# Small loads at the start, routing steps and a filler moved in a one-core convolution, attention and expert kernel

## The chip, the cores and the metric

One core of a Trainium2 chip runs the kernel. Times are microseconds (us) of the device, from the launch of the program to its end; the trace gives each instruction's start and duration on each engine (PE is TensorE, PEld its weight loads, DVE VectorE, ACT ScalarE, POOL GpSimd, SP SyncE; ACTq and SPq are the issues of transfers by those two). The metric is the median time of an execution.

## The reference

Input x is 4 images of 32 x 32 positions with 256 channels, so four samples of 1024 tokens. All is float32.

```python
theta, phi, g = xf @ W_theta + b_theta, xf @ W_phi + b_phi, xf @ W_g + b_g     # 256 -> 32 each
attn = softmax(einsum('bnf,bmf->bnm', theta, phi))                            # 1024 x 1024 per sample
x = x + (attn @ g) @ W_out + b_out                                            # "the convolution"
t = x as tokens
t = t + nystrom_attention(layernorm(t))   # 8 heads, 128 landmarks, iterative pseudo-inverse (6 steps), w_qkv, w_out, b_out
n = layernorm(t)
probs = softmax(n @ W_gate)               # 16 experts
top_g, top_i = top_k(probs, 2)            # the two best experts of each token, with their gates
t = t + sum over the two of  gate * (gelu(n @ W1[e]) @ W2[e])                  # 256 -> 512 -> 256
```

## The kernel before

Every engine runs a program of its own, written out in order by hand; semaphores tie them. B = 4 samples pass one after another through the convolution and the attention, in tiles of 128 tokens (NT = 8 tiles a sample); then the experts run over 79 blocks of 128 rows, two halves of a double buffer at a time. An engine that waits holds everything behind it in its program.

**Start.** SyncE issues the loads in this order: x of sample 0 in two halves (semaphores `x_first`, `x_loaded`), w_qkv and w_out1 (`raw_w_loaded`), four copies of w_out0, b_out0 and b_out1 spread over the partitions, two stores that clear the cell list (256 KB, and a tail of 0.5 KB that is written as one 4-byte piece from each partition), and W_gate; the last of these counts for `weights_loaded`. ScalarE issues, in turn, the weights and the bias of theta, theta again, g and phi (`tpg_loaded`). TensorE turns x (`turn(-4)`, `turn(-2)`), then runs `awake(7, 5)`, transposes of the identity that nobody reads, waits for `tpg_loaded`, and projects (`project_tpg`); ScalarE and VectorE add the biases as they copy (`tpg_out`, `phi_out`). Then come the first scores, and `prepare(n)`, which turns w_qkv and w_out1. `awake` runs in other places too. GpSimd waits for `weights_loaded` before its first `add_bias`, which makes `xb` = x + b_out0 of the whole sample; VectorE waits for `xb_ready` ahead of its loop over the tiles, and so ahead of `maxima(2)`.

**Loop of the convolution.** In slot s, TensorE does `turn_probs(s)`, `scores(s + 2)`, `values(s - 1)`, `finish(s - 2)`; ScalarE the exponentials and the copies `turned`; VectorE `maxima(s + 2)` (negated row maxima of the scores), `rows0(s - 2)` (the output of a tile out of PSUM, and its mean and variance) and `norm0(s - 3)`, for which GpSimd's `deviation` makes the inverse deviation. GpSimd then adds b_out1 to the tile (L508), and behind the last tile `add_bias` of the next sample (L461). `rows0(t)` needs `finish(t)`; `norm0(t)` needs the deviation.

**End of the loop.** TensorE turns the first four normed tiles in slot 7 (`turn(0)`), fills with `awake(5, 2)` in slot 8, does `values(7)` and `finish(6)`, then `keys(4)`, which needs VectorE's copy `bulk(0)`, and in slot 9 `finish(7)`; then `keys(5)`, `value_rows(12)`, `turn(6)` (needs `norm0(7)`), `value_rows(13)`, in samples 1 to 3 `ranks` (needs `counted`), and `keys(10)`, which needs VectorE's copy `bulk(6)`. VectorE's order is `norm0(7)`, `bulk(4)`, `run_sums(0)`, `bulk(12)`, `bulk(6)`, `run_sums(1)`.

**Routing.** While sample i (1 to 3) passes the convolution, VectorE routes the tokens of sample i - 1 in pieces, `route(s)`, at the end of slot s: s = 3 the two best of each token (`top_two`, L1579, eight instructions), s = 4 and 5 their indices (`index`, L1585), s = 6 `picks`, `keep`, `one_hots`, and s = 7 `either` (L1612) and `counted` (L1619).

L733 is the helper of all transposes, also of the filler; L770 that of all projections, `project_tpg` and `keys`; L921 is `values`, L937 `finish`, L838 `scores` of the convolution, L1482 VectorE's `bulk`, L1656 the norms, L1494 the maxima, L1672 and L1674 the first two instructions of `rows0`.

Of the kernel before, what the change touches and what calls it, by code (L numbers as in the profile page):

```python
# [46 lines left out]
def conv_attn_nystrom_moe_kernel(  # L47
# [5 lines left out]
    NT = N // P  # L53
    TT = T // P
    KC = D // P
    F = w_theta.shape[1]
# [32 lines left out]
    with ExitStack() as ctx:  # L89
        def sb(name, shape, dt=F32):  # L90
            return ctx.enter_context(nc.sbuf_tensor(name, shape, dt))

        def sem(name):
            return ctx.enter_context(nc.semaphore(name))
# [14 lines left out]
        bias_col = sb("bias_col", [P, 1])  # L109
# [18 lines left out]
        kT = part(4, 2).rearrange("p (c n) -> p c n", c=KC)  # L128
# [127 lines left out]
        tpg_loaded = sem("tpg_loaded")  # L256
# [3 lines left out]
        raw_w_loaded = sem("raw_w_loaded")  # L260
# [328 lines left out]
        def _(sp):  # L589
            load_x = lambda j: sp.dma_start(xs, x_dram.rearrange("p (b t) d -> b p t d", t=NT)[j]).then_inc(x_loaded, 16)  # L590
            for first, loaded_part in ((0, x_first), (NT // 2, x_loaded)):
                sp.dma_start(xs[:, first:first + NT // 2], x_dram[:, first:first + NT // 2]).then_inc(loaded_part, 16)

            sp.dma_start(arena[:, RAW:RAW + 6 * D].rearrange("p (r d) -> p r d", d=D),
                         w_qkv.rearrange("(r p) d -> p r d", p=P)).then_inc(raw_w_loaded, 16)
            sp.dma_start(arena[:, RAW + 6 * D:RAW + 8 * D].rearrange("p (r d) -> p r d", d=D),
# [56 lines left out]
            i = B - 1  # L653
# [77 lines left out]
        def transposes(pe, dst_bank, srcs):  # L731
            for n, s in enumerate(srcs):
                mm = pe.transpose(PS[0:s.shape[1], dst_bank, n * P:n * P + s.shape[0]], s, ident[0:s.shape[0], 0:s.shape[0]])  # L733
            return mm

        @block.tensor
        def _(pe):
            pe.wait_ge(ident_ready, 1)

            i = 0  # L740

            def awake(bank, times):

                for n in range(times):
                    transposes(pe, bank, [ident[:]] * 4)
# [12 lines left out]
            def turn(n, src, half, j=None):  # L758

                for c in range(KC):  # L760
                    bulk_free(n + c)
                    if j == B - 1 and n + c in LAST_PREV:
                        last = LAST_PREV[n + c]
                        pe.wait_ge(bulk_act if last % 2 else bulk_dve, (act_count if last % 2 else dve_count)(j, last))
                    srcs = [src[:, 4 * half + t, c * P:(c + 1) * P] for t in range(4)]
                    transposes(pe, unit_bank(n + c, j), srcs).then_inc(bulk_mm, 1)
# [54 lines left out]
            def phi_in(j):  # L821

                pe.wait_ge(tpg_ready, j * 2 + 2)
                pe.wait_ge(phi_ready, j * 2 + 2)
# [33 lines left out]
            turn(-4, xs, 0)  # L858
            pe.wait_ge(x_loaded, 16)
            turn(-2, xs, 1)  # L860
            awake(7, 5)
            pe.wait_ge(tpg_loaded, 16 * 8)
            bulk_done(-3)
            project_tpg(0)
# [5 lines left out]
            def prepare(n):  # L870
                srcs = [raw[:, r, c * P:(c + 1) * P] for r in (2 * n, 2 * n + 1) for c in range(KC)]
                transposes(pe, PREP_BANK[n], srcs).then_inc(prep_mm, 1)

            pe.wait_ge(padded, 1)
            phi_in(0)
            for k in range(2):
                scores(0, k)
            pe.wait_ge(raw_w_loaded, 32)
            for n in range(2):
                prepare(n)  # L880

            for i in range(B):
                def copied(u):
# [3 lines left out]
                def turn_probs(u, k):  # L887
                    if k == 0:
                        pe.wait_ge(s_exp, i * UNITS + u + 1)
                        if u >= 1:  # L890
                            copied(u - 1)
                    mm = transposes(pe, 2 + k, [Pm[:, u % 2, (4 * k + n) * P:(4 * k + n + 1) * P] for n in range(4)])
                    if k == 1:
                        mm.then_inc(t_mm, 1)
# [108 lines left out]
                for s in range(NT + 2):  # L1003
                    for k in range(2):
                        if s < NT:
                            turn_probs(s, k)
                    if s == 2 and i >= 1:
                        gate_turned(i - 1)
                    for k in range(2):
                        if s + 2 < NT:  # L1010
                            scores(s + 2, k)
                    if s == 1:
                        pe.wait_ge(g_ready, i + 1)
                        if i >= 1:

                            bulk_done(23, i - 1)
                    if s == NT:
                        awake(5, 2)
                    if 1 <= s <= NT:
                        values(s - 1)  # L1020
                    if s == 1 and i >= 1:
                        gate(i - 1)
                    if s == 2 and i >= 1:
                        pe.wait_ge(sample_done, i)
                    if s >= 2:
                        finish(s - 2)

                    if s == NT - 1:
                        pe.wait_ge(xn_ready, i * NT + NT // 2)
                        turn(0, xn, 0)  # L1030
                    if s == NT:
                        bulk_done(1)
                        keys(4, 0, 0)
# [258 lines left out]

        @block.scalar
        def _(act):
            c = lambda ap: ap.rearrange("(f o) -> f o", o=1)
            for k, (w, b) in enumerate(((w_theta, b_theta), (w_theta, b_theta), (w_g, b_g), (w_phi, b_phi))):
                act.dma_start(w_tpg[:, :, F * k:F * k + F], w.rearrange("(c p) f -> p c f", p=P)).then_inc(tpg_loaded, 16)
                act.dma_start(bias_col[F * k:F * k + F, :], c(b)).then_inc(tpg_loaded, 16)
            act.wait_ge(padded, 1)
            act.activation(warm[:], small[:, 0:1], ACT.Exp)  # L1300

            i = 0
# [166 lines left out]
        def _(dve):  # L1469
# [4 lines left out]
            i = 0  # L1474

            def bulk(n, dst, scale=None, j=None):
                dve.wait_ge(bulk_mm, mm_count(i if j is None else j, n))
                src = PS[:, unit_bank(n, i if j is None else j), :]
                if scale is not None:
                    cp = dve.tensor_scalar(dst, src, scale, None, ALU.mult)  # L1480
                else:
                    cp = dve.tensor_copy(dst, src)  # L1482
                cp.then_inc(bulk_dve, 1)

            def maxima(u, pass_no=None):
                dve.wait_ge(s_mm, (i if pass_no is None else pass_no) * UNITS + u + 1)
                if u >= 2:
                    dve.wait_ge(s_exp, i * UNITS + u - 1)
                src = PS[:, s_banks(u):s_banks(u) + 2, :].rearrange("p b n -> p (b n)")
                dst = neg_max[:, u % 2, 0:1]  # L1490
                if u >= 2 * NT:

                    src, dst = src.rearrange("p (h m) -> p h m", m=M), neg_max[:, u % 2, :]
                dve.tensor_reduce(dst, src, AX.X, ALU.max, negate=True).then_inc(s_max, 1)  # L1494
# [126 lines left out]
            for i in range(B):  # L1621
# [39 lines left out]
                def norm0(t):  # L1661
                    dve.wait_ge(dev_ready, i * NT + t + 1)
                    norm(x1[:, t, :], t).then_inc(xn_ready, 1)
# [116 lines left out]
                def route(s):  # L1780

                    if s == 3:
                        for t in range(NT):
                            top_two(i, t)
                    elif s in (4, 5):
                        for t in range((s - 4) * NT // 2, (s - 3) * NT // 2):
                            index(i, t)
                    elif s == 6:
                        picks(i)
                        keep(i)  # L1790
                        one_hots(i)
                    elif s == 7:
                        either(i)
                        counted(i)
# [9 lines left out]
                for s in range(NT + 2):  # L1804
                    if s == 0 and i >= 1:
                        bulk(22, xT[:, 0, 512:1024], j=i - 1)
                    if s == 2 and i >= 1:
                        logits_out(i - 1)
                    if s + 2 < NT:
                        maxima(s + 2)  # L1810
                    if s == 1 and i >= 1:
                        gate_out(i - 1)
                    if s >= 2:
                        rows0(s - 2)
                        if s == 3:

                            if i >= 1:
                                dve.wait_ge(xn2_stored, i * (16 * 3))
                        if s >= 3:
                            norm0(s - 3)  # L1820
                    if s == NT - 1:
                        bulk(0, xT[:, 0, 0:512])
                    if i >= 1:
                        route(s)
                def run_sums(half):
                    n = 6 * half
                    dve.wait_ge(bulk_act, act_count(i, n + 1))
# [4 lines left out]
                                                AX.X, ALU.add)  # L1832
                    return ins

                norm0(NT - 1)
                bulk(4, kT[:, 0, 0:512])
                run_sums(0)
                bulk(12, v[:, 0:2, :].rearrange("p t d -> p (t d)"))
                bulk(6, xT[:, 0, 512:1024])
# [331 lines left out]
```

## Time and profile before

| | |
|---|---|
| median of 3 runs | 896.77 us (895.48 to 897.61) |
| profiled execution | 896.08 us, span 894.3 us |
| mean granted TensorE clock | 0.997 |
| busy share of the span | PE 97%, PEld 76%, DVE 59%, ACT 50%, POOL 41% |

The span runs from the first to the last instruction of the profiled execution; its time holds 1.8 us more, around the program. A busy share is a mean over stages with different limits: which engine the others wait for is read stage by stage. Matmuls are pipelined, so a busy PE is not a PE at its peak.

### The profile page before, as it was taken

To read this page: it belongs to the slowest core of one execution; us is meant where nothing else is said; L and a number is where in the kernel's file an instruction comes from. 1 tells how busy PE (TensorE), PEld (TensorE's weight loads), DVE (VectorE), ACT (ScalarE), POOL (GpSimd) and SP (SyncE) were. 2 spreads that over 40 slices of the span, in tenths; PEclk is the share of its full clock that TensorE was granted. 3 is DMA by queue.
4 is the path that set the end of the run, shared out by engine and by line. 5 is a ranking of instruction groups with operands and counts; after the bars stand their busy time and mean duration, and the time that the engine had idled before them with its cause. 6 is when DMAs were issued, how large, how long until landed. Compare 5 with 4: busy or idle time off the path is not lost.

```text
span 894.3 us, 19816 instructions
## 1 busy us (share of the span) xinstructions
PE 868.4 (97%) x6705; PEld 677.4 (76%) x6706; DVE 527.5 (59%) x1537; ACT 447.6 (50%) x1061; POOL 366.1 (41%) x457
## 2 busy tenths in 40 slices
PE   7999999999999999999999999999999999999996
PEld 5566777566777666777766677789999999999995
DVE  4676767787767787776878786755642222222221
ACT  3625367634358553338572536945444444444441
POOL 3240003161222133331313222454777665666765
PEclk9999999999999999999999999999999999999998
DMA  4100000300000210000142005596544443343331
GB/s 130 49 1 1 1 2 25 119 1 2 1 1 1 81 64 1 1 2 2 37 154 95 1 1 70 197 339 172 76 79 76 73 66 60 62 65 62 58 54 12
DMA packets 49774, 51.27 MB, mean 57 GB/s; under 512 B 12832, under 2 KB 42912, under 8 KB 49696
## 3 DMA queue, kind: packets, MB, share of 16 engines
q0 software_dynamic: 16768, 19.01, 13.0%
q1 hardware_dynamic: 30608, 31.11, 11.5%
q8 instruction: 45, 0.74, 0.4%
q10 hardware_dynamic: 2320, 0.14, 0.2%
q14 instruction: 33, 0.27, 0.1%
HBM read 33.13 MB, written 19.06 MB: 58 GB/s over the span
## 4 chain that ended last, share of the span: by engine, by line
PE 82%; DVE 9%; issue 3%; DMA 2%; POOL 2%; ACT 1%; ACTq 0%; POOLq 0%; SPq 0%; DVEq 0%
PE PS L1223 14%; PE PS L1234 14%; PE PS L733 13%; PE PS L1115 8%; PE PS L770 7%; PE PS L849 4%; PE PS L843 4%; PE PS L921 3%; PE PS L942 3%; PE PS L1040 2%; PE PS L838 2%; DVE neg_max L1494 2%; PE PS L926 2%; DMA out_dram<-low,row_of 2%; PE PS L937 1%
## 5 line engine op out<-in xcount | busy, mean ns | idle before, releaser
L2134 DVE TENSOR_SCALAR low<-PS,slot_gate 128x256 f32<-128x256 f32 x79 | 38.2, 484 | 196.8 <-DMA out_dram<-low,row_of 104.7
L1223 PE MATMUL PS<-low 128*128 128x128 f32 x1264 | 154.1, 275 | 0.0
L1494 DVE TENSOR_REDUCE neg_max<-PS 128x1 f32<-128x1024 f32 (+1 forms) x96 | 117.3, 1222 | 58.3 <-PE PS L849 21.6
L1234 PE MATMUL PS<-arena,low 128*128 x632 | 149.4, 380 | 0.2 <-issue 0.2
L1223 PEld LDWEIGHTS PS<-low 128*128 128x128 f32 x1264 | 147.5, 192 | 0.1
L733 PE MATMUL PS<-ident,arena 128*128 128x128 f32 x1008 | 132.3, 275 | 7.1 <-ACT arena L1353 4.6
L1353 ACT COPY arena<-PS 128x1024 f32<-128x1024 f32 x96 | 98.2, 1022 | 79.0 <-PE PS L733 79.0
L733 PEld LDWEIGHTS PS<-ident,arena 128*128 128x128 f32 x1008 | 114.7, 143 | 27.8 <-issue 17.8
L1234 PEld LDWEIGHTS PS<-arena,low 128*128 128x128 f32 x632 | 114.1, 191 | 12.6 <-issue 0.4
L1433 ACT ACTIVATE low<-PS 128x512 f32<-128x512 f32 x79 | 47.2, 597 | 147.0 <-PE PS L1223 147.0
L1340 ACT ACTIVATE arena<-PS,neg_max 128x1024 f32<-128x1024 f32 x64 | 71.6, 1119 | 66.4 <-DVE neg_max L1494 66.1
L466 POOL DMA_INDIRECT cells_scratch<-pick_no,place_i x48 | 46.6, 970 | 135.8 <-DVE place_i L1714 57.6
L1345 ACT ACTIVATE arena<-PS,neg_max 128x128 f32<-128x128 f32 x256 | 89.8, 382 | 19.3 <-DVE neg_max L1494 19.3
L570 POOL DMA_INDIRECT out_dram<-low,row_of x47 | 74.3, 1582 | 43.9 <-SPq L715 29.5
L1424 ACT COPY low<-arena 128x1024 f32 x79 | 82.6, 1046 | 19.1 <-issue 19.1
L489 POOL DMA_INDIRECT xg<-rows_scratch,token_of x79 | 79.1, 1001 | 23.6 <-issue 21.5
L453 POOL TENSOR_SCALAR aggr<-aggr 128x1 f32<-128x1 f32 x64 | 14.8, 231 | 148.2 <-DVE aggr L1653 87.0
L1115 PE MATMUL PS<-arena 128*128 128x256 f32 x320 | 74.4, 386 | 0.0
L1115 PEld LDWEIGHTS PS<-arena 128*128 128x128 f32 x320 | 59.2, 190 | 11.2 <-issue 4.0
L521 POOL COPY inv_spread<-head_inv 128x128 f32<-128x128 f32 x64 | 18.0, 310 | 118.1 <-DVE head_inv L1630 118.1
L568 POOL DMA_INDIRECT out_dram<-low,row_of x32 | 50.9, 1592 | 32.9 <-SPq L715 10.4
L770 PE MATMUL PS<-arena,low 128*128 128x512 f32 x128 | 61.3, 603 | 1.7 <-DMA bias_col<-in_L_conv_b_phi_dram 1.7
(279 smaller groups left out, 1359.8 us busy)
## 6 DMA issues: line engine op xcount, KB each, us to landing
arena<-in_L_ffn_W_dram SPq DMA_DIRECT2D x32, 512.0 KB, 8.9
out_dram<-t SPq DMA_DIRECT2D x4, 1024.0 KB, 8.7
arena<-in_x_dram SPq DMA_DIRECT2D x3, 1024.0 KB, 6.4
rows_scratch<-arena SPq DMA_DIRECT2D x4, 512.0 KB, 3.6
rows_scratch<-arena SPq DMA_DIRECT2D x8, 256.0 KB, 2.6
xg<-rows_scratch,token_of POOLq DMA_INDIRECT x79, 2.9
out_dram<-low,row_of POOLq DMA_INDIRECT x79, 3.8
arena<-in_x_dram SPq DMA_DIRECT2D x2, 512.0 KB, 4.6
```

Source lines behind the costliest of these rows:

```text
L489: pool.indirect_dma_start(xg[:, n % ROWS_IN, :], None, rows, bass.IndirectOffsetOnAxis(ap=token_of[:, n:n + 1], axis=0)).then_inc(xg_loade ...
L570: ins = pool.indirect_dma_start(out_rows, to, y_sb[:, n % 4, :], None, bounds_check=last_row, oob_is_err=False, compute_op=ALU.add)
L733: mm = pe.transpose(PS[0:s.shape[1], dst_bank, n * P:n * P + s.shape[0]], s, ident[0:s.shape[0], 0:s.shape[0]])
L770: mm = pe.matmul(PS[0:m, bank, :], w[c], src[:, c, half * 512:half * 512 + 512], start=c == 0, stop=c == KC - 1)
L1115: mm = pe.matmul(bank[:, o:o + 2 * M], RX[:, g, h, 0, :], RX[:, g, h].rearrange("p r m -> p (r m)"), start=True, stop=True)
L1223: mm = pe.matmul(PS[:, 2 + p, hc * P:(hc + 1) * P], w1_now[:, p, c * H + hc * P:c * H + (hc + 1) * P], xgT[:, p, c, :], start=c == 0, stop ...
L1234: mm = pe.matmul(PS[:, 6 + p, 0:D], hT[:, p, c, :], w2_sb[:, bass.ds(e * (HC * D) + c * D, D)], start=c == 0, stop=c == HC - 1)
L1340: act.activation(Pm[:, u % 2, :], src, ACT.Exp, bias=neg_max[:, u % 2, 0:1], accum_out=row_sum[:, u % NT:u % NT + 1]).then_inc(s_exp, 1)
L1345: ins = act.activation(Pm[:, u % 2, o:o + M], src[:, o:o + M], ACT.Exp, bias=neg_max[:, u % 2, h:h + 1], accum_out=head_sum[:, u % 2, h:h ...
L1353: act.copy(PT[:, u % 2, :], PS[:, 2:4, :].rearrange("p b n -> p (b n)")).then_inc(t_act, 1)
L1424: act.copy(w1_now[:, p, :], w1_sb[:, bass.ds(e * (KC * H), KC * H)]).then_inc(w1_staged, 1)
L1494: dve.tensor_reduce(dst, src, AX.X, ALU.max, negate=True).then_inc(s_max, 1)
```

## The change

- SyncE issues the four bias loads (behind x, ahead of w_qkv); ScalarE issues the four weight loads alone.
- TensorE's filler ahead of the first projection is one group of four transposes and not five groups.
- `prepare(0)` stands ahead of the first scores, `prepare(1)` behind them.
- The filler `awake(5, 2)` in slot 8 of the convolution is gone, in all four samples.
- `route(3)` to `route(6)` stand one slot later, in front of `rows0` and, where the slot has maxima, behind these; `route(7)` (`either`, `counted`) stands behind `norm0(7)`.
- `bulk(4)` stands ahead of `norm0(7)`, in all four samples.

```diff
@@ SyncE
             for first, loaded_part in ((0, x_first), (NT // 2, x_loaded)):
                 sp.dma_start(xs[:, first:first + NT // 2], x_dram[:, first:first + NT // 2]).then_inc(loaded_part, 16)
 
+            for k, b in enumerate((b_theta, b_theta, b_g, b_phi)):
+                sp.dma_start(bias_col[F * k:F * k + F, :], b.rearrange("(f o) -> f o", o=1)).then_inc(tpg_loaded, 16)
             sp.dma_start(arena[:, RAW:RAW + 6 * D].rearrange("p (r d) -> p r d", d=D),
                          w_qkv.rearrange("(r p) d -> p r d", p=P)).then_inc(raw_w_loaded, 16)
@@ TensorE, start
             turn(-2, xs, 1)
-            awake(7, 5)
+            awake(7, 1)
             pe.wait_ge(tpg_loaded, 16 * 8)
...
             pe.wait_ge(padded, 1)
+            pe.wait_ge(raw_w_loaded, 32)
+            prepare(0)
             phi_in(0)
             for k in range(2):
                 scores(0, k)
-            pe.wait_ge(raw_w_loaded, 32)
-            for n in range(2):
-                prepare(n)
+            prepare(1)
@@ TensorE, loop of the convolution
-                    if s == NT:
-                        awake(5, 2)
                     if 1 <= s <= NT:
                         values(s - 1)
@@ ScalarE
-            c = lambda ap: ap.rearrange("(f o) -> f o", o=1)
-            for k, (w, b) in enumerate(((w_theta, b_theta), (w_theta, b_theta), (w_g, b_g), (w_phi, b_phi))):
+            for k, w in enumerate((w_theta, w_theta, w_g, w_phi)):
                 act.dma_start(w_tpg[:, :, F * k:F * k + F], w.rearrange("(c p) f -> p c f", p=P)).then_inc(tpg_loaded, 16)
-                act.dma_start(bias_col[F * k:F * k + F, :], c(b)).then_inc(tpg_loaded, 16)
@@ VectorE, loop of the convolution
                     if s + 2 < NT:
                         maxima(s + 2)
+                    if 1 <= s < NT and i >= 1:
+                        route(s - 1)
                     if s == 1 and i >= 1:
                         gate_out(i - 1)
                     if s >= 2:
...
                     if s == NT - 1:
                         bulk(0, xT[:, 0, 0:512])
-                    if i >= 1:
-                        route(s)
...
+                bulk(4, kT[:, 0, 0:512])
                 norm0(NT - 1)
-                bulk(4, kT[:, 0, 0:512])
+                if i >= 1:
+                    route(NT - 1)
                 run_sums(0)
```

## Rows read from the trace of the kernel before

**Rows 1.** The page's chain that ended last, by engine.

```profile
PE 82%; DVE 9%; issue 3%; DMA 2%; POOL 2%; ACT 1%; ACTq 0%; POOLq 0%; SPq 0%; DVEq 0%
```

**Rows 2.** Timeline of the start: start, duration, engine, line [idle before, releaser].

```profile
7.41 2.35 PE L733 MATMUL PS<-ident 128*128 128x128 f32 x20
...
11.42 3.70 PE L770 MATMUL PS<-arena,low 128*128 128x512 f32 x8 [1.66 <-DMA bias_col<-in_L_conv_b_phi_dram]
...
17.24 1.09 PE L733 MATMUL PS<-ident,arena 128*128 128x128 f32 x8
...
17.84 4.53 POOL L461 TENSOR_TENSOR arena<-arena,low 128x2048 f32<-128x2048 f32 x1 [13.29 <-DMA wgate_sb<-in_L_ffn_W_gate_dram]
...
24.98 1.22 DVE L1494 TENSOR_REDUCE neg_max<-PS 128x1 f32<-128x1024 f32 x1 [1.73 <-PE PS L838]
```

**Rows 3.** Timeline, end of the convolution in sample 0.

```profile
46.55 1.04 PE L733 MATMUL PS<-ident 128*128 128x128 f32 x8
...
47.43 0.68 DVE L1482 COPY arena<-PS 128x512 f32<-128x512 f32 x1
...
48.62 1.88 PE L770 MATMUL PS<-arena,low 128*128 128x512 f32 x4
...
57.26 1.98 PE L770 MATMUL PS<-arena,wk_turned 128*128 128x512 f32 x4 [0.16 <-DVE arena L1482]
```

**Rows 4.** Timeline, end of the convolution in sample 2, VectorE and TensorE.

```profile
319.93 1.13 PE L838 MATMUL PS<-arena 32*128 32x512 f32 x4
...
320.82 0.70 DVE L1579 MAX8 top_now<-logits_now 128x8 f32<-128x16 f32 x8
...
332.25 0.68 DVE L1482 COPY arena<-PS 128x512 f32<-128x512 f32 x1
...
332.85 0.72 DVE L1612 TENSOR_TENSOR both<-oh 128x128 bf16<-128x128 bf16 x1
...
333.37 1.88 PE L770 MATMUL PS<-arena,low 128*128 128x512 f32 x4
...
333.72 0.42 DVE L1619 TENSOR_TENSOR_SCAN cum<-restart,both 128x128 bf16<-128x128 bf16 x1
...
334.06 0.14 DVE L1672 RECIPROCAL row_inv<-row_sum 128x1 f32<-128x1 f32 x1
...
335.09 0.59 PE L937 MATMUL PS<-low 128*128 128x256 f32 x2
...
335.91 0.48 DVE L1674 SCALAR_TENSOR_TENSOR arena<-PS,row_inv,arena 128x256 f32<-128x256 f32 x1
...
338.29 0.81 DVE L1656 TENSOR_SCALAR arena<-arena,aggr 128x256 f32<-128x256 f32 x1 [0.81 <-POOL aggr L454]
...
339.02 0.68 DVE L1482 COPY arena<-PS 128x512 f32<-128x512 f32 x1
...
342.13 1.98 PE L770 MATMUL PS<-arena,wk_turned 128*128 128x512 f32 x4
```

**Rows 5.** DMA issues of 0 to 30: KB each, us to landing.

```profile
bias_col<-in_L_conv_b_phi_dram ACTq DMA_DIRECT2D x1, 0.1 KB, 6.8
cells_scratch<-arena SPq DMA_DIRECT2D x1, 0.5 KB, 10.8
wgate_sb<-in_L_ffn_W_gate_dram SPq DMA_DIRECT2D x1, 16.0 KB, 10.6
```

**Rows 6.** Stretches of the start: busy us by engine (PE, PEld, DVE, ACT, POOL), PEclk, DMA share, GB/s.

```profile
11.00:12.00 1.00, 0.58 (x2) 0.35 (x3) 0.00 (x0) 0.00 (x0) 0.00 (x0) 1.00 0.85 264
12.00:13.00 1.00, 1.00 (x4) 0.52 (x3) 0.00 (x0) 0.00 (x0) 0.00 (x0) 1.00 0.08 5
```

**Rows 7.** Timeline of GpSimd, the same stretch.

```profile
333.07 0.73 POOL L508 TENSOR_TENSOR arena<-arena,low 128x256 f32<-128x256 f32 x1
...
338.22 0.72 POOL L508 TENSOR_TENSOR arena<-arena,low 128x256 f32<-128x256 f32 x1
...
339.86 4.53 POOL L461 TENSOR_TENSOR arena<-arena,low 128x2048 f32<-128x2048 f32 x1
```

## Prediction

> **What bounds the kernel now.** I read the page's chain first: four fifths of the span is TensorE, a tenth VectorE, and the transfers hold 2% [rows 1]. That says only that an edit counts where TensorE is waiting, so the three stretches that the diff touches were read one by one.
>
> The first is the start. On the timeline TensorE has turned x, spins on the identity, and then stands 1.66 us until the bias of phi has landed; the first projection starts at 11.42 [rows 2]. The reader should also see the other late arrival: GpSimd starts the first `add_bias` only at 17.84, released by the load of W_gate, works 4.53 us, and VectorE waits for it ahead of `maxima(2)`, which ran at 24.98, 2.6 us behind the end of `add_bias` [rows 2]. So that second chain is idle cover today, and it is what a faster start runs into.
>
> The second is the end of the convolution in sample 0, the third the same place in samples 1 to 3, where routing is mixed in. In sample 0 TensorE's filler stands directly ahead of work that was ready, and the key projection `keys(10)` waits 0.16 us for VectorE [rows 3]. In sample 2, which I take for 1 and 3 too (their rows repeat it within 0.1 us), TensorE runs without a gap through the filler up to `keys(10)`, and VectorE's row of copies ends just as `keys(10)` starts: two engines tied [rows 4].
>
> **The start.** The eighth load of ScalarE's queue lands 6.8 us after its issue [rows 5], so it was issued near 4.6, some 0.55 us apiece (estimate from those rows). With four loads on ScalarE and the four biases behind two of x on SyncE, the last is issued near 3.3. The upper bound for its landing is the same 6.8 us: 10.1. Below, TensorE itself is the bound: 16 of 20 fillers go, so of 2.35 us from 7.41 only 0.5 stays, and it is free at 7.9 [rows 2]. x, the only large load now ahead of the biases on their queue, has landed before that. I take 8.5, nearer to the lower end because the megabyte of weights no longer stands between.
>
> Behind the projection the order is rigid (evictions, scores, maxima), and half of the 1.09 us of weight transposes, `prepare(0)`, moves into the wait for phi: 0.55 us more [rows 2]. TensorE alone would have `maxima(2)` at 24.98 - (11.42 - 8.5) - 0.55 = 21.5. But `add_bias` ends at 17.84 + 4.53 = 22.37 if W_gate lands as before, so `maxima(2)` comes at 22.4: a gain of **2.55 us**. The loads of the start could land as late as 9.4 without changing that.
>
> Does W_gate land as before? Its issue moves from about 7.2 (17.8 - 10.6) behind four more issues to about 9.3. But in the stretch from 11 to 12 the transfers are still busy (0.85), from 12 to 13 next to nothing moves, and W_gate lands 5.5 us later, right behind the 0.5 KB tail of the cell list, written to memory in four-byte pieces, whose landing takes 10.8 us [rows 5, 6]. An issue at 9.3 is still ahead of that end; the same bytes drain by the same time. So I take 17.8 unchanged. Bounds: the row's 10.6 us kept from the issue gives 19.9, `maxima(2)` at 24.5 and a gain of 0.5; an earlier landing gives at most TensorE's 3.5.
>
> The weights' loads, w_qkv and w_out, also go back by 2 us at the issue; they are needed behind the second projection, near 12, and the data still queue behind x. ScalarE's four issues fewer cost and bring nothing by themselves: its first copy waits for TensorE.
>
> **The end of the convolution, sample 0.** Without the filler (1.04 us, at 46.55) `values(7)` and what follows moves up until `keys(4)`, at 48.62, meets the copy `bulk(0)`, which ends at 47.43 + 0.68 = 48.11: a gain of 0.46. VectorE has its copy `bulk(4)` out of the way earlier, so the 0.16 us of waiting at `keys(10)` goes too [rows 3]. **-0.6 us.**
>
> **Samples 1 to 3**, in sample 2's times [rows 4]. (a) `top_two` used to fill VectorE's wait for `scores(6)`, which end at 319.93 + 1.13 = 321.06; it began at 320.82. With `maxima(6)` ahead of it VectorE waits there, and all behind it slips 0.28 us. (`maxima(7)` comes about 0.3 us earlier, which the transposes behind it take up, and TensorE gives that back at the next wait.) `bulk(0)` goes from 332.25 to 332.53, ends at 333.21, and `keys(4)`, which TensorE could start 0.95 us earlier without the filler, starts at 333.26 and not 333.37: the filler's time becomes a wait of some 0.75 us for `bulk(0)`. (b) `either` and `counted`, 334.06 - 332.85 = 1.21 us, leave the place ahead of `rows0(6)`. What is late next is `rows0(7)`: it needs `finish(7)`, which TensorE has queued behind `keys(4)`, ending at 335.09 + 0.59 - 0.11 = 335.57. So its eviction starts at 335.68 and not 335.91: 0.23 us of the 1.21 are got. (c) `norm0(7)` waits 0.81 us for GpSimd; `bulk(4)`, now at 339.02, a copy of the shape of `bulk(0)`, which holds VectorE for 332.85 - 332.25 = 0.60, fits into that wait: 0.60 got. (d) The 1.21 us come back behind `norm0(7)`, where nothing covers them: `run_sums(0)`, the copies and then `keys(10)` queue behind. Sum: -0.23 - 0.60 + 1.21 = **+0.38 us a sample, +1.15 for three**. TensorE's own path would be earlier there, so VectorE decides. Bounds: nothing, if some cover exists that I don't see, and 1.21 - 0.23 = 0.98 a sample, if `bulk(4)` brings nothing.
>
> The filler's other use would be the granted clock. After 1.66 us of standing TensorE ran at 1.00 [rows 2, 6]; the new waits are shorter, so I put nothing there.
>
> **The sum.** -2.55 - 0.6 + 1.15 = -2.0 us. The profiled execution took 896.08 with a span of 894.3, so it would take 894.1; the median of the runs lies 0.69 above it, and on that scale it is 894.8.
>
> **Rivals.**
>
> *The gain is larger.* W_gate lands earlier, so that TensorE's path decides at the start (-3.5 in place of -2.55), with the rest as above: -3.0, 893.8. Nothing in the rows shows the tail landing faster, but its bytes could start up to a microsecond earlier.
>
> *W_gate goes back with its issue.* By the constant 10.6 us [rows 5] the start gains 0.5 and the whole is -0.5 - 0.6 + 1.15 = 0.05: 896.8. For it speaks that it is issued last; against it that the queue ahead of it was full until 12.
>
> *Splitting brings little*, since all loads still share the same transfer engines. If the last of the eight lands at 10.7, TensorE's path has `maxima(2)` at 24.98 - 0.7 - 0.55 = 23.7, a gain of 1.25: total -0.7, 896.1. The page "DMA: Bandwidth & Descriptors" of the Trainium skill, section "Issuing engines are not separate DMA queues", says that loads issued by several engines interleave on the same DMA engines and that this saves only issue time. By that rule it is this rival; the trace agrees as far as an 0.1 KB bias took 6.8 us beside the big loads. Against it: here the order changes too, the big weights go behind.
>
> *Slower: `counted` is locked out.* `norm0(7)` takes 0.81 us beside a GpSimd add that began at 338.22 and ends 0.15 us before it does [rows 4, 7]: in every sample this one takes twice the others, so some VectorE instructions do stop for GpSimd. `counted` would now start (339.02 - 338.29) + (333.72 - 332.85) = 1.60 us behind the start of `norm0(7)`; the long `add_bias` starts 339.86 - 338.29 = 1.57 us behind it. If `counted`, which reads two tiles, must wait for the 4.53 us add, `run_sums(0)` comes 4.4 us later in samples 1 and 2 (sample 3 has no such add): +8.8, total +6.8, 903.6. It decides by 0.03 us of order. Against it: `either`, which also reads two tiles, ran from 332.85 beside the add at 333.07 with neither lengthened (0.72 and 0.73, as elsewhere). The page "SBUF — State Buffer", section "Who interferes with whom", of the Trainium skill says that a VectorE instruction with two SBUF inputs and a GpSimd instruction that reads SBUF exclude each other, the second to issue waiting for the first. By that rule this rival is the forecast; the row of `either` does not agree, the row of `norm0(7)` (one input) shows that such a lock exists.
>
> **How the numbers follow.** Forecast 0.45, larger gain 0.15, W_gate late 0.15, split without effect 0.10, locked out 0.15. The forecast's own range is 893.7 to 895.7 (0.1 to 0.6 us a sample in place of 0.38, and 0.3 us either way at the start). The range given, 892.8 to 897.8, takes in the first four and leaves out the last. A measurement of this kernel tells 0.2% from no change, 1.8 us, that is 894.98; the forecast lies close to it, so of its 0.45 I count 0.30 as faster and 0.15 as same. Faster 0.30 + 0.15 = 0.45; same 0.15 + 0.15 + 0.10 = 0.40; slower 0.15.
>
> **What would show it.** In the changed profile: the first projection between 8 and 9.4; `add_bias` still at about 17.8 and `maxima(2)` directly at its end; `keys(10)` of sample 0 about 3.1 us earlier than before; and from there to `keys(10)` of sample 3 a loss of some 1.1 us, with TensorE waiting for VectorE there in samples 1 to 3. Wrong it would be by `add_bias` starting elsewhere, or by `counted` taking more than its 0.42 us.

## The result and the profile after

The changed kernel takes **908.64 us** (median of five, 906.86 to 914.84) beside 896.31 us of the kernel before on the same chip: a ratio of 1.0152 (95% interval 1.0130 to 1.0174), 1.5% slower. (The medians differ by 12.3 us, the ratio gives 13.6.) The profiled execution took 914.84 us (span 913.1, mean granted clock 0.984) and is the longest of the five. Its trace has one costly stretch, at the start, that the other four, by their times and their mean clocks of 0.988 to 0.991, seem mostly to lack; no trace of them shows it.

**The start**, timelines of TensorE, GpSimd and VectorE, beside [rows 2]:

```profile
8.00 3.60 PE L772 MATMUL PS<-arena,low 128*128 128x512 f32 x8
...
19.25 4.52 POOL L461 TENSOR_TENSOR arena<-arena,low 128x2048 f32<-128x2048 f32 x1 [14.69 <-DMA wgate_sb<-in_L_ffn_W_gate_dram]
...
23.55 0.65 PE L923 MATMUL PS<-arena,low 128*32 128x128 f32 x16
...
23.80 2.36 DVE L1492 TENSOR_REDUCE neg_max<-PS 128x1 f32<-128x1024 f32 x2 [4.19 <-POOL arena L461]
...
27.31 1.94 PE L735 MATMUL PS<-ident,arena 128*128 128x128 f32 x8 [3.11 <-ACT arena L1351]
```

The first projection starts 3.4 us earlier. But W_gate comes 1.4 us later than in [rows 2], `add_bias` ends at 23.77, `maxima(2)` starts right behind it, and TensorE, which is now ahead of the other engines, stands 3.11 us for the exponentials that need those maxima. What the clock does then is in two stretches (columns as in [rows 6]):

```profile
24.00:27.00 3.00, 0.20 (x8) 0.00 (x0) 2.16 (x2) 1.94 (x3) 0.71 (x3) 0.88 0.65 177
27.00:40.00 13.00, 12.69 (x65) 7.66 (x66) 4.33 (x9) 6.33 (x12) 0.82 (x2) 0.50 0.12 40
```

The granted clock drops to 0.50 (1.2 of 2.4 GHz) while TensorE stands and stays there up to 40 us: a lead becomes a lag. The transfers (columns as in [rows 5]):

```profile
bias_col<-in_L_conv_b_phi_dram SPq DMA_DIRECT2D x1, 0.1 KB, 4.4
cells_scratch<-arena SPq DMA_DIRECT2D x1, 0.5 KB, 10.9
wgate_sb<-in_L_ffn_W_gate_dram SPq DMA_DIRECT2D x1, 16.0 KB, 10.6
```

**The end of the convolution, sample 0**, TensorE, beside [rows 3]: `keys(4)`, then `keys(10)`, which now waits for nobody.

```profile
52.89 1.98 PE L772 MATMUL PS<-arena,low 128*128 128x512 f32 x4 [0.26 <-DVE arena L1480]
...
61.31 1.88 PE L772 MATMUL PS<-arena,wk_turned 128*128 128x512 f32 x4
```

**The same place in sample 1** (sample 2 repeats it), VectorE, GpSimd and TensorE, beside [rows 4, 7]:

```profile
199.63 0.81 DVE L1654 TENSOR_SCALAR arena<-arena,aggr 128x256 f32<-128x256 f32 x1 [0.21 <-POOL aggr L454]
200.36 0.73 DVE L1610 TENSOR_TENSOR both<-oh 128x128 bf16<-128x128 bf16 x1
...
200.52 0.73 POOL L508 TENSOR_TENSOR arena<-arena,low 128x256 f32<-128x256 f32 x1 [0.23 <-DVE arena L1654]
201.21 4.51 POOL L461 TENSOR_TENSOR arena<-arena,low 128x2048 f32<-128x2048 f32 x1
...
201.24 4.76 DVE L1617 TENSOR_TENSOR_SCAN cum<-restart,both 128x128 bf16<-128x128 bf16 x1
205.92 1.25 DVE L1828 TENSOR_REDUCE low<-arena 128x64 f32<-128x512 f32 x2
...
206.06 0.23 PE L953 MATMUL PS<-both,below_h 128*128 128x128 bf16 x1 [2.73 <-DVE cum L1617]
...
208.42 3.78 PE L772 MATMUL PS<-arena,wk_turned 128*128 128x512 f32 x4 [2.08 <-DVE arena L1480]
211.99 2.91 PE L1059 MATMUL PS<-low 128*128 128x128 f32 x16
```

`counted` begins 0.03 us behind `add_bias` and takes 4.76 us, ending 0.28 us behind it; in [rows 4] it takes 0.42. TensorE stands 2.73 and then 2.08 us, and its next two groups run at half clock: the stretch from 208 to 214 us has 0.50. In sample 3, where GpSimd has no next sample to prepare, the same order costs little:

```profile
499.88 0.81 DVE L1654 TENSOR_SCALAR arena<-arena,aggr 128x256 f32<-128x256 f32 x1 [0.21 <-POOL aggr L454]
500.61 0.73 DVE L1610 TENSOR_TENSOR both<-oh 128x128 bf16<-128x128 bf16 x1
501.49 0.42 DVE L1617 TENSOR_TENSOR_SCAN cum<-restart,both 128x128 bf16<-128x128 bf16 x1
...
504.33 1.99 PE L772 MATMUL PS<-arena,wk_turned 128*128 128x512 f32 x4 [0.45 <-DVE arena L1480]
```

**Where the time is**, by one method for all kernels: each ScalarE instruction of a trace is set against the same one of the kernel before, and the median difference of a stretch is that kernel's lag there (us, negative is a lead). "Early" is the stretch from 30 to 45 us, "late" that behind the sample's convolution. The labels are those of the experiments below.

| profiled execution | sample 0, early | sample 0, late | sample 1, late | sample 2, late | sample 3, late |
|---|---|---|---|---|---|
| changed kernel | +4.7 | +4.0 | +11.5 | +19.1 | +19.6 |
| e5, stand behind `counted` filled | +0.5 | -0.2 | +5.0 | +9.9 | +10.4 |
| e6, stand at the start filled | -1.2 | -1.9 | +5.5 | +13.1 | +13.6 |
| e7, only `route(7)` moved | +0.4 | +0.4 | +7.8 | +15.4 | +16.2 |
| e10, `add_bias` in eight | +2.6 | +1.8 | +2.8 | +3.9 | +4.5 |
| e12, only the start | -2.1 | -2.1 | -2.2 | -2.3 | -2.2 |
| e11, the parts that hold | -2.3 | -3.1 | -3.4 | -3.6 | -3.6 |

The reader should see the two steps of 7.5 us in the first row, one in sample 1 and one in sample 2, and 0.5 in sample 3. In that row no more than 0.1 us is added behind the attention of sample 3.

### The profile page after: what moved, and what is told of

Read it like the earlier page. It is cut to its first block, busy times and chain, and to the rows that moved or that the text cites. A ratio compares the mean times of both kernels' runs of the same rounds, so it can differ in the third digit from the quotient of the medians.

```text
span 913.1 us, 19721 instructions
## 1 busy us (share of the span) xinstructions
PE 876.5 (96%) x6657; PEld 679.6 (74%) x6658; DVE 536.2 (59%) x1537; ACT 448.0 (49%) x1061; POOL 366.0 (40%) x457
## 4 chain that ended last, share of the span: by engine, by line
PE 84%; DVE 8%; issue 4%; POOL 1%; ACT 1%; DMA 1%; POOLq 0%; DVEq 0%; SPq 0%; ACTq 0%
PE PS L1223 15%; PE PS L1234 15%; PE PS L735 12%; PE PS L1115 8%; PE PS L772 7%; PE PS L851 4%; PE PS L845 3%; PE PS L923 3%; PE PS L944 3%; PE PS L840 2%; PE PS L1040 2%; PE PS L928 2%; PE PS L939 1%; DVE neg_max L1492 1%; PE PS L1059 1%
## 5 line engine op out<-in xcount | busy, mean ns | idle before, releaser
L735 PE MATMUL PS<-ident,arena 128*128 128x128 f32 x1008 | 135.1, 279 | 7.4 <-ACT arena L1351 5.3
L735 PEld LDWEIGHTS PS<-ident,arena 128*128 128x128 f32 x1008 | 117.0, 145 | 29.5 <-issue 18.9
L570 POOL DMA_INDIRECT out_dram<-low,row_of x47 | 74.3, 1582 | 44.0 <-SPq L717 26.6
L453 POOL TENSOR_SCALAR aggr<-aggr 128x1 f32<-128x1 f32 x64 | 14.8, 232 | 150.8 <-DVE aggr L1651 90.1
L1304 ACT ACTIVATE arena<-PS 128x512 f32<-128x512 f32 x40 | 24.1, 602 | 84.4 <-PE PS L772 56.2
```

The costliest lines, as they stand in the source:

```text
L570: ins = pool.indirect_dma_start(out_rows, to, y_sb[:, n % 4, :], None, bounds_check=last_row, oob_is_err=False, compute_op=ALU.add)
```

## The experiments

**Theory A**, formed on the trace above: GpSimd's `add_bias` locks `counted` out in samples 1 and 2; TensorE stands behind it and loses its clock as well; the start has a second, smaller cost of the same kind behind the late W_gate. **Its rivals**: the start is the main cost (B); the clock falls there anyway (E); the filler had held it up (F). All ratios are to the kernel before on the same chip.

| run | median us | before | ratio (95%) | `counted`, sample 1 |
|---|---|---|---|---|
| e1_route7_back | 900.14 | 899.34 | 1.0012 (0.9994 to 1.0030) | 0.42 |
| e2_gate_first | 908.48 | 899.34 | 1.0102 (1.0084 to 1.0121) | 4.75 |
| e3_both | 896.51 | 899.34 | 0.9962 (0.9946 to 0.9977) | 0.42 |
| e4_either_early | 900.05 | 899.34 | 1.0013 (0.9987 to 1.0039) | 0.41 |
| e5_lock_filled | 907.27 | 896.47 | 1.0109 (1.0088 to 1.0131) | 4.79 |
| e6_start_filled | 909.30 | 896.47 | 1.0132 (1.0117 to 1.0147) | 4.76 |
| e7_before_route7 | 911.24 | 896.47 | 1.0166 (1.0150 to 1.0181) | 4.76 |
| e8_before_nofill | 895.98 | 896.47 | 0.9996 (0.9985 to 1.0006) | 0.42 |
| e9_either_inside | 909.88 | 895.76 | 1.0134 (1.0105 to 1.0162) | 0.42 |
| e10_add_in_eight | 898.91 | 895.76 | 1.0028 (1.0008 to 1.0048) | 0.98 |
| e11_routing_before | 891.71 | 895.76 | 0.9954 (0.9938 to 0.9970) | 0.42 |
| e12_start_only | 894.87 | 895.76 | 0.9997 (0.9978 to 1.0015) | 0.42 |

**e1: `route(7)` back** (on the changed kernel).

```diff
                     if s == NT - 1:
                         bulk(0, xT[:, 0, 0:512])
+                        if i >= 1:
+                            route(NT - 1)
...
                 norm0(NT - 1)
-                if i >= 1:
-                    route(NT - 1)
```

> The changed kernel with `either` and `counted` at their old place (behind `bulk(0)`, slot 7), all else as changed. Theory A (lock plus clock): `counted` ran 4.76 us in samples 1 and 2 because GpSimd's `add_bias` began 0.03 us ahead of it, 4.3 us lost each, and TensorE's stand behind it brought 6.8 us at half clock, 3.3 us lost each: 15 us go, 908.6 - 15 = 893.5 us, `counted` 0.42 us in all samples, no stretch at half clock behind the convolution. Theory B (the start is the cost: W_gate late, TensorE standing 3.1 us, clock at half): about 907.5 us, only the 0.4 us a sample come back.

The ratio falls from 1.0152 to 1.0012: 1.4%, 12.5 us. `counted` takes 0.42 us, and the clock behind the convolution of sample 1 is 1.00. Theory B falls; A's 15 was 2.5 us too much.

**e2: W_gate ahead of the clearing stores** (on the changed kernel), and **e3**: e1 and e2 together.

```diff
+            sp.wait_ge(wgate_cleared, 1)
+            sp.dma_start(wgate_sb[:, :, 0:E], ...).then_inc(weights_loaded, 16)
             sp.wait_ge(padded, 1)
             sp.dma_start(cells_dram[0:E * LIST * P]..., ...)
             sp.dma_start(cells_dram[E * LIST * P:], ...)
-            sp.wait_ge(wgate_cleared, 1)
-            sp.dma_start(wgate_sb[:, :, 0:E], ...).then_inc(weights_loaded, 16)
```

> The changed kernel with W_gate's load issued ahead of the two stores that clear the cell list. Theory A: W_gate lands near 12 us in place of 19.2, `add_bias` is out of the path, TensorE does not stand 3.1 us at the start and its clock stays; 908.6 - 2.3 = 906.3 us, and the profiled run shows no half clock between 26 and 40 us; the two later stretches stay. Theory B: the start is the cost, 896 us or less. Rival C: the latency of W_gate's load comes from its own 64-byte pieces and not from the stores ahead of it; then it lands near 18 all the same and nothing changes (908 us).

> Both edits: W_gate ahead of the clearing stores, and `either` and `counted` at their old place. Theory A: 893.5 - 2.3 = 891.2 us, faster than the kernel before by some 5 us, made up of 3.5 at the start, 0.6 in sample 0 and up to 0.3 a sample. Theory B: as with W_gate's edit alone, within 1 us of it.

The transfers and then GpSimd and VectorE in e2:

```profile
wgate_sb<-in_L_ffn_W_gate_dram SPq DMA_DIRECT2D x1, 16.0 KB, 4.2
cells_scratch<-arena SPq DMA_DIRECT2D x1, 0.5 KB, 10.4
```

```profile
11.91 4.50 POOL L461 TENSOR_TENSOR arena<-arena,low 128x2048 f32<-128x2048 f32 x1 [7.36 <-DMA wgate_sb<-in_L_ffn_W_gate_dram]
...
21.89 1.22 DVE L1492 TENSOR_REDUCE neg_max<-PS 128x1 f32<-128x1024 f32 x1 [1.73 <-PE PS L840]
```

W_gate now lands 4.2 us behind its issue and not 10.6: the delay came from the two stores ahead of it, and rival C falls. Which of the two it was, no run separates; where both stand ahead, the small one's landing takes about as long as W_gate's (10.9 and 10.6 us in the changed kernel). `add_bias` is out of the path, `maxima(2)` waits for TensorE again and runs 3.1 us earlier than in [rows 2]; from 24 to 40 us the clock is 1.00. Against the changed kernel e2 gains 0.5%, e3 against e1 as much, and e3 is faster than the kernel before.

**e4: `either` ahead of `norm0(7)`, `counted` behind it** (on the changed kernel).

```diff
+                if i >= 1:
+                    either(i)
                 norm0(NT - 1)
                 if i >= 1:
-                    route(NT - 1)
+                    counted(i)
```

> The changed kernel with `either` moved ahead of `norm0(7)`, and `counted` left behind it. `counted` then starts 0.7 us ahead of `add_bias` in place of 0.03 us behind it. Theory A (who starts first holds the other out): `counted` takes 0.42 us, perhaps a little more beside the 0.7 us add of b_out1; `add_bias` at most 0.4 us later; 908.6 - 15 = 893.5 us. Rival D (the place behind `norm0(7)` is itself the cost, or the scan is slow beside any GpSimd work): 905 to 909 us.

VectorE and GpSimd in e4, sample 1:

```profile
197.03 0.41 DVE L1617 TENSOR_TENSOR_SCAN cum<-restart,both 128x128 bf16<-128x128 bf16 x1
...
197.19 0.78 POOL L508 TENSOR_TENSOR arena<-arena,low 128x256 f32<-128x256 f32 x1 [0.23 <-DVE arena L1654]
197.94 4.52 POOL L461 TENSOR_TENSOR arena<-arena,low 128x2048 f32<-128x2048 f32 x1
...
199.92 1.28 DVE L1828 TENSOR_REDUCE low<-arena 128x64 f32<-128x512 f32 x2
```

`counted` is still behind `norm0(7)`, but 0.91 us ahead of `add_bias`: 0.41 us, and the loss is gone as in e1. The place is not the cost (rival D falls); the order against GpSimd is. The last line is `run_sums(1)`, two reductions with one input each: they begin inside `add_bias` and take the 1.28 us that they take in the changed kernel behind its end (208.47). So not everything that VectorE begins there waits.

**e5: the lock kept, TensorE's stand filled** (on the changed kernel; the filler's results are read by nobody).

```diff
+                if 1 <= i < B - 1:
+                    pe.wait_ge(pr_used, i * UNITS + NT)
+                    awake(1, 8)
                 if i >= 1:
                     ranks()
```

> The changed kernel with TensorE's wait for `counted` filled in samples 1 and 2: eight groups of four transposes of the identity (about 4.2 us) ahead of `ranks`. Everything else as changed, `counted` still 4.76 us. Theory A (a lock of 4.3 us and, because TensorE then stands, 6.8 us at half clock, which cost another 3.3): the clock stays at 1.0 behind the convolution, `keys(10)` starts at the same distance behind `norm0(7)` as in the changed kernel, and 6.6 us of the 15 come back: 902.0 us, ratio to before near 1.007. Rival E (the clock falls there whatever TensorE does before): 908.6 us, ratio 1.015.

TensorE in e5, sample 1, then the stretch that follows:

```profile
198.99 3.66 PE L735 MATMUL PS<-ident 128*128 128x128 f32 x32
202.48 0.22 PE L953 MATMUL PS<-both,below_h 128*128 128x128 bf16 x1
...
204.29 1.98 PE L772 MATMUL PS<-arena,wk_turned 128*128 128x512 f32 x4 [1.53 <-DVE arena L1483]
206.11 1.95 PE L1062 MATMUL PS<-low 128*128 128x128 f32 x16
```

```profile
204.00:211.00 7.00, 6.71 (x31) 4.65 (x32) 5.22 (x12) 0.60 (x1) 0.00 (x0) 1.00 0.00 0
```

`norm0(7)` began at 195.47 in e5, so `keys(10)` follows it by 8.82 us, as in the changed kernel (208.42 - 199.63 = 8.79) and against 3.84 in [rows 4]: the wait for VectorE is the same 5.0 us longer. But the clock stays at 1.00, and `keys(10)` takes 1.98 and not 3.78. The step in the table of lags shrinks from 7.5 to about 5.0 a sample, so the clock's share is 2.5 in the profiled execution and not the 3.3 that A expected. Rival E falls. The median shows less: from 1.0152 to 1.0109 is 3.9 us of the 6.6 that A expected, and the two intervals just touch.

**e6: TensorE's stand at the start filled** (on the changed kernel).

```diff
                 for s in range(NT + 2):
+                    if i == 0 and s == 2:
+                        awake(1, 6)
```

> The changed kernel with TensorE's stand at the start (3.11 us ahead of `turn_probs(2)` of sample 0) filled by six groups of transposes of the identity. W_gate lands as late as before this edit and `maxima(2)` stays near 23.8. Theory A: no half clock between 26 and 40 us, 3.4 to 6.8 us less: 902 to 905 us, and less spread from run to run. Rival E: the clock falls all the same, 908.6 us. Rival G (the late W_gate costs by itself, not through the clock): 908.6 us with the clock at 1.0.

TensorE in e6, and a stretch:

```profile
24.16 2.84 PE L735 MATMUL PS<-ident 128*128 128x128 f32 x24
27.33 1.06 PE L735 MATMUL PS<-ident,arena 128*128 128x128 f32 x8 [0.33 <-ACT arena L1353]
```

```profile
27.00:40.00 13.00, 12.67 (x121) 7.80 (x122) 8.97 (x18) 9.83 (x18) 3.62 (x8) 1.00 0.13 44
```

`add_bias` began at 19.27, as late as in the changed kernel, and `turn_probs(2)` at 27.33 and not 27.31; yet the lag at 40 us is -1.2 and not +4.7. In the profiled executions the fallen clock alone makes 5.9 us. The median did not follow: 1.0132 lies inside the changed kernel's interval, so A's 902 to 905 is missed. Rival G (the late W_gate costs by itself, not through the clock) has the median right, but in the trace the start is 1.2 us ahead with W_gate as late as in the changed kernel. The likely reason is that most executions of the changed kernel lose little there: this one, with a clock of 1.00 at the start, has a mean clock of 0.990, and theirs are 0.988 to 0.991. No trace of them shows it.

**e7: only `route(7)` moved** (on the kernel before).

```diff
-                    if i >= 1:
+                    if i >= 1 and s < NT - 1:
                         route(s)
...
                 norm0(NT - 1)
+                if i >= 1:
+                    route(NT - 1)
                 bulk(4, kT[:, 0, 0:512])
```

> The kernel before with one edit: `either` and `counted` behind `norm0(7)`, ahead of `bulk(4)`. Theory A: that alone brings the lock and the clock's fall in samples 1 and 2, and their 1.2 us with nothing to hide them in all three: 2 x 7.5 + 0.4 x 3 = 16 us, ratio 1.018, `counted` 4.7 us in samples 1 and 2 and 0.42 in sample 3. Rival B (the lock needs the other edits, which bring the two instructions together): below 1.005, `counted` 0.42 us everywhere.

```profile
196.05 0.81 DVE L1656 TENSOR_SCALAR arena<-arena,aggr 128x256 f32<-128x256 f32 x1 [0.81 <-POOL aggr L454]
196.78 0.73 DVE L1612 TENSOR_TENSOR both<-oh 128x128 bf16<-128x128 bf16 x1
197.65 4.76 DVE L1619 TENSOR_TENSOR_SCAN cum<-restart,both 128x128 bf16<-128x128 bf16 x1
```

This one move costs 1.0166, all that the whole change costs: 7.4, 7.6 and 0.8 us in the three samples.

**e8: only the filler of slot 8 removed** (on the kernel before).

```diff
-                    if s == NT:
-                        awake(5, 2)
```

> The kernel before without the filler `awake(5, 2)` in slot 8, nothing else. Theory A: 0.5 us gained in sample 0, nothing in samples 1 to 3, where the filler's time becomes a wait for `bulk(0)`; the clock stays at 1.0 behind it: ratio 0.9995. Rival F (the filler holds the clock up): one or more stretches at half clock behind the convolutions, 3.4 us each, ratio 1.004 to 1.015.

The ratio is 0.9996. The trace shows a gain of 0.4 us in sample 0, next to nothing in samples 1 to 3 (`keys(4)` waits there for `bulk(0)`), and no half clock behind the convolutions, so rival F falls.

**e9: both instructions inside `add_bias`** (on the changed kernel).

```diff
                 norm0(NT - 1)
+                run_sums(0)
                 if i >= 1:
                     route(NT - 1)
-                run_sums(0)
```

> The changed kernel with `run_sums(0)` ahead of `either` and `counted`, so that `either` too comes some 0.4 us behind the start of `add_bias` in samples 1 and 2. Theory A in its strict form (any VectorE instruction with two tiles in SBUF as inputs waits for a GpSimd add that began ahead of it): `either` takes about 4 us or more in place of 0.73, and `counted` 0.42 behind it; time as in the changed kernel or 1 us less, 907 to 909 us. Rival H (only the scan is locked out): `either` stays at 0.73 and `counted` takes about 3.3 us.

VectorE and GpSimd in e9, sample 1:

```profile
198.92 4.50 POOL L461 TENSOR_TENSOR arena<-arena,low 128x2048 f32<-128x2048 f32 x1
...
199.25 4.75 DVE L1610 TENSOR_TENSOR both<-oh 128x128 bf16<-128x128 bf16 x1
204.15 0.42 DVE L1617 TENSOR_TENSOR_SCAN cum<-restart,both 128x128 bf16<-128x128 bf16 x1
```

Now `either` is the one that takes 4.75 us, and `counted` behind it 0.42. So it is not the scan: whichever of the two comes behind the start of `add_bias` waits for its end. Rival H falls.

**e10: `add_bias` as eight instructions** (on the changed kernel).

```diff
-                pool.tensor_tensor(xb, xs, bo0.unsqueeze(1).broadcast_to([P, NT, D]), ALU.add).then_inc(xb_ready, 1)
+                for t in range(NT):
+                    ins = pool.tensor_tensor(xb[:, t:t + 1, :], xs[:, t:t + 1, :], bo0.unsqueeze(1), ALU.add)
+                ins.then_inc(xb_ready, 1)
```

> The changed kernel with `add_bias` issued as eight instructions of one tile (about 0.57 to 0.73 us each) in place of one of 4.5 us. Theory A (the lock lasts as long as the GpSimd instruction that began first): `counted` takes 0.42 us plus at most one piece, about 1.0 to 1.2 us; TensorE stands under 1.5 us there, no half clock behind the convolution; 908.6 - 14 = 895 us. Rival I (GpSimd keeps the port as long as it has work queued): `counted` 4.5 us or more all the same, 908 us.

VectorE and GpSimd in e10, sample 1:

```profile
199.10 5.64 POOL L462 TENSOR_TENSOR arena<-arena,low 128x256 f32<-128x256 f32 x8
...
199.13 0.98 DVE L1619 TENSOR_TENSOR_SCAN cum<-restart,both 128x128 bf16<-128x128 bf16 x1
```

The same order, 0.03 us behind the start, but `counted` waits for one piece only: 0.98 us. GpSimd has seven more pieces queued and does not keep VectorE out (rival I falls). The price is 5.64 us of GpSimd in place of 4.51. By the ratio 11 of 13.6 us come back (1.0152 to 1.0028). A's 895 us is missed by 4: in the profiled execution TensorE still waits 1.21 us at `keys(10)`, with its clock at 1.00, and the start lags by 2.6 us.

**e11: the parts that hold, with W_gate early.** The kernel before with the change's start (as in e12), e2's edit, and:

```diff
-                    if s == NT:
-                        awake(5, 2)
...
+                bulk(4, kT[:, 0, 0:512])
                 norm0(NT - 1)
-                bulk(4, kT[:, 0, 0:512])
```

> The kernel before with the parts of the change that hold by these runs: biases on SyncE, one filler group at the start, `prepare(0)` ahead, no filler at the convolution's end, `bulk(4)` ahead of `norm0(7)`, and W_gate's load ahead of the clearing stores; all routing at its old place. Theory A: 3.1 us at the start, 0.6 in sample 0, 0.2 to 0.6 in each of samples 1 to 3: 4.4 to 5.5 us less than before, ratio 0.994 to 0.995. Rival (the routing's order is neutral): 3.4 us, ratio 0.9962 as with the routing's first pieces moved.

891.71 us, 4.1 us faster than the kernel before and the fastest of all: the lead is 2.3 us behind the start, 3.1 at the end of sample 0, and only 0.5 more in samples 1 to 3. A's 0.2 to 0.6 a sample was too much. The interval (0.9938 to 0.9970) holds A's ratio and the rival's 0.9962 alike, so it does not decide whether the order of the other routing pieces matters.

**e12: only the start of the change** (on the kernel before; besides, `prepare(0)` ahead of the scores and ScalarE without the bias loads, as in the change).

```diff
+            for k, b in enumerate((b_theta, b_theta, b_g, b_phi)):
+                sp.dma_start(bias_col[F * k:F * k + F, :], b.rearrange("(f o) -> f o", o=1)).then_inc(tpg_loaded, 16)
             sp.dma_start(arena[:, RAW:RAW + 6 * D]..., w_qkv...)
...
-            awake(7, 5)
+            awake(7, 1)
```

> The kernel before with the start of the change alone (biases on SyncE, one filler group, `prepare(0)` ahead; W_gate still issued last). Theory A: first projection near 8, W_gate lands 1 to 1.5 us later than before, `maxima(2)` 1 to 1.5 us earlier, 1.2 us gained where the clock stays up and 1 to 3 lost where it falls behind the stand of 3 us: ratio 0.998 to 1.002. Rival (as was forecast): W_gate lands at 17.8, `maxima(2)` at 22.4, ratio 0.997.

0.9997, with executions from 892.8 to 900.2. In the profiled one W_gate took 8.6 us and not 10.6, `add_bias` began at 17.27 (A had it later than before), `maxima(2)` at 22.87, TensorE stood 0.79 us and kept its clock: 2.1 us gained. W_gate's arrival is what varies: with its late issue `add_bias` began between 17.27 and 19.27 in eight profiled executions (the changed kernel, e1, e4 to e6, e9, e10, e12). In six of the seven without e6's filler part of the stretch from 26 to 34 us ran at half clock; in e12, and in e2, e3 and e6, none did.

## Why the prediction was wrong

**The step that failed: (d), the price of 0.42 us for `counted` behind `norm0(7)`.** The rival that named the lock had its place, its 0.03 us of order and its price (4.4 us in samples 1 and 2, none in sample 3) right; the forecast gave it 0.15 and put `counted` at 0.42 where it took 4.76. The argument against the rival was misread: `either`, it said, "ran from 332.85 beside the add at 333.07 with neither lengthened", but in that row `either` had begun 0.22 us ahead of the add. Begun behind one, it takes 4.75 us (e9). A row of two instructions side by side says whether the one that began second is held; there that was GpSimd's add. The Trainium skill, "SBUF — State Buffer", section "Who interferes with whom", says that issue order decides who blocks and that the other blocks fully; for VectorE as the second the runs agree, with 4.76 us behind `add_bias` and 0.41 ahead of it (e4). For GpSimd as the second these rows show no full wait: its add took 0.73 us behind `either`, as elsewhere, and 0.78 behind `counted` (e4).

**The clock: "the new waits are shorter, so I put nothing there".** That counted only the waits of the forecast, not those of the rivals nor of the spread. TensorE stood 2.73 and 2.08 us behind the lock, and 2.5 us a sample went with the clock (e5, profiled execution). So samples 1 and 2 cost 7.5 us each, some 4.4 by the lock, 2.5 by the clock and 0.6 by the longer order; the rival had 4.4 and 0.38.

**The start, -2.55 us.** The first projection at 8.00 lies at the early end of the 8 to 9.4 where it was put. `add_bias` "still at about 17.8" took one row for a quantity that spreads: 17.27 to 19.27 with a mean of 18.4 in the eight executions above, 17.84, 18.74 and 18.90 with the old start (before, e7, e8). So the later issue changed little, but the row was an early one. What was left out is what happens to TensorE when it is early and xb is not: it stands, and in some executions loses its clock. Measured by itself the start gains 2.1 us where the clock stays (e12), 1.2 where W_gate comes at 19.27 (e6), and in the median 0.3 (interval -1.3 to +2.0). The bias of phi landed 4.4 us behind its issue in place of 6.8, so the rival without effect falls; queue and order changed together, and the runs do not tell the two apart.

**Sample 0, -0.6 us**: right, 0.7 in the changed kernel, 0.4 by the filler alone (e8). **The order of routing, +0.38 us a sample**: right in mechanism, 0.5 in sample 3, where GpSimd has no `add_bias`. `bulk(4)` did shorten VectorE's wait ahead of `norm0(7)` from 0.81 to 0.21 us. With routing left alone (e11) this is worth only 0.5 us over three samples, the missing filler included: `keys(10)` of sample 2 waits for nobody there, so TensorE decides.

The sum by what was measured, medians for the start and profiled executions for the rest: -0.3 (start) - 0.5 (sample 0) + 2 x 7.5 (samples 1 and 2) + 0.6 (sample 3) = 14.8 us; the ratio gives 13.6, with an interval of 11.6 to 15.6.

## What to carry to other kernels

Before an instruction of VectorE with two inputs in SBUF is moved, look up which GpSimd instruction starts around its new place, and how long that one is: 0.03 us decided over 4.3 us, and cutting the GpSimd instruction into eight left a loss of 0.56 (e10). When a change makes TensorE early, ask what else has to be there by then; an early engine that stands may lose more by its clock than it was early. A small load that others wait for belongs ahead of stores on its queue that nobody waits for yet (e2).

## What the runs showed of the hardware

- Begun just behind a GpSimd add, `either` and `counted`, which have two inputs in SBUF each, waited for that one instruction and not for GpSimd's queue: 4.76 us behind one of 4.51, 0.98 behind the first of eight. One input does not settle it: `run_sums(1)` inside `add_bias` was not lengthened (e4), but `norm0(7)` behind the start of a GpSimd add took 0.81 us [rows 4, 7], and the norms of other tiles 0.38.
- W_gate, 16 KB, landed 8.6 to 11.7 us behind its issue in the eleven profiled executions in which two stores of the cell list stood ahead of it on the queue, and 4.2 to 4.5 us in the three in which it stood ahead of them (e2, e3, e11).
- In the profiled run of e3, VectorE stood 4.88 us in sample 1 for something that the trace only calls remote, TensorE stood 2.70 us behind it and lost its clock there too. e1, e2 and e4, on the same chip, show a delay of 1.5 to 2.6 us at that place, the runs on other chips at most 0.3; it may be why e3's profiled execution shows less than its ratio. What it is stays open.

```profile
244.50 1.23 DVE L1492 TENSOR_REDUCE neg_max<-PS 128x1 f32<-128x1024 f32 x1 [4.88 <-remote]
...
246.64 2.08 PE L1115 MATMUL PS<-arena 128*128 128x256 f32 x4 [2.70 <-DVE arena L1903]
```
